# Convolution over exactly the image's blocks, instead of a padded grid with masks

### Which function is being tuned?

```python
def _gn(v, G=8, eps=1e-5):      # 8 groups of two channels, per image
    g = v.reshape(B_, G, C_ // G, H_, W_)
    m = jnp.mean(g, axis=(2, 3, 4), keepdims=True)
    s = jnp.var(g, axis=(2, 3, 4), keepdims=True)
    return ((g - m) / jnp.sqrt(s + eps)).reshape(v.shape)

# layer 0: one 3x3 kernel per image (turned by an angle found from the image), zero padding 1
x = x + conv0(_gn(x), weights_of_image)
# layer 1: 3x3 circular convolution (fft2 / ifft2 in the reference)
x = x + conv1(_gn(x), weight)
```

### What does the change do?

The input is shifted and padded where it is laid out, so that both layers compute 128 x 256 = 32768 blocks per image, 32 chunks of 1024 columns and no 33rd. A chunk is four rows of 256; a matmul's moving operand is two rows of 256 with a stride between them, in layer 0 rows of 257, in layer 1 rows of 258 (256 and a copy of the first column), and a block row below may lie in another slot. The masks in PSUM are gone. Outside the last chunk of an image, `hi1` waits for the matmuls alone and `bn_stats` and `lo1` come after it; before, it waited for `bn_stats`. In the first image VectorE takes the sums of every fourth chunk, which ScalarE took before. The norm's statistics are corrected for a constant that is now worked out by small matmuls (`means`), and the output's bias is worked out on GpSimd. The parts of the diff:

```diff
-PITCH = W // 2 + 1
-TROWS = H // 4 + 1
-FOUT = TROWS * PITCH
-FIN = (TROWS + 1) * PITCH + 1
+NROW, NCOL = H // 4, W // 2
+XROWS, XPITCH = NROW + 1, NCOL + 1
+FIN = XROWS * XPITCH
+FOUT = NROW * NCOL
 BANK = 512
 CB = 2
 CH = CB * BANK
-NFULL = FOUT // CH
-NCH = NFULL + 1
-TAIL = FOUT - NFULL * CH
-EDGE = TAIL + PITCH + 2
-ROWS_CH = 4
+ROWS_CH = CH // NCOL
+NCH = FOUT // CH
+LAST = NCH - 1
+XCH = ROWS_CH * XPITCH
+PITCH = NCOL + 2
+SLOT = ROWS_CH * PITCH
...
 def by_act(b, n):
     if b == 0:
-        return n < TAIL0
+        return n < TAIL0 and n % 4 != 3
     return n < 2 if b == 1 else 0 < n < 3
...
+MEANS_AT, MEANS_IN = {}, {}
+for _b in range(B):
+    _j = JOB0[_b * NCH + LAST]
+    _at, MEANS_IN[_b] = ((_j + 3, 0), _j + 3) if _b == 0 else ((_j + 2, 1), _j + 3) if _b == B - 1 else ((_j + 4, 0), _j + 5)
+    MEANS_AT[_at] = (_b, MEANS_IN[_b])
...
         def x1_slot(g):
-            return (g % RING) * CH
+            return (g % RING) * SLOT
+        def x1_at(g, part):
+            a = x1_slot(g)
+            return planes[:, part, a:a + SLOT].rearrange("p (r w) -> p r w", w=PITCH)[:, :, 0:NCOL]
...
+            def row_at(layer, i, n, r):
+                base = i - i % NCH
+                if layer == 0:
+                    return nat_at(i) + r * XPITCH if r < ROWS_CH or n == LAST else nat_at(i + 1)
+                return x1_slot(base + n) + r * PITCH if r < ROWS_CH else x1_slot(base + (n + 1) % NCH)
             def quarter(layer, i, n, job, k, half, kind, q, first, last):
                 whl, xhl, dj = PASSES[k]
                 rows = slice(64 * half, 64 * half + 64)
-                w = min(BANK, reads(n) - q * BANK)
-                off = q * BANK + dj + (PITCH if half != kind and kind else 0)
+                r = 2 * q + (1 if half != kind and kind else 0)
                 bank = CB * (job % SLOTS) + q
                 lhs = (wc0 if layer == 0 else wc1)[rows, (i // NCH) % 2, whl, kind, dj, :]
-                if layer == 0:
-                    planes, a = nat_at(i)
-                    a += off
-                    return nc.tensor.matmul(ps[64 * kind:64 * kind + 64, bank, 0:w], lhs, planes[rows, xhl, a:a + w],
-                                            start=first, stop=last)
-                a = x1_slot((i // NCH) * NCH + n) + off
-                done = 0
-                while done < w:
-                    z = (a + done) % RCOLS
-                    part = min(w - done, RCOLS - z)
-                    ins = nc.tensor.matmul(ps[64 * kind:64 * kind + 64, bank, done:done + part], lhs,
-                                           x1[rows, xhl, z:z + part], start=first and done == 0, stop=last and done + part == w)
-                    done += part
-                return ins
+                a, z = row_at(layer, i, n, r) + dj, row_at(layer, i, n, r + 1) + dj
+                to = ps[64 * kind:64 * kind + 64, bank, :]
+                one = planes[rows, xhl, a:a + NCOL]
+                if abs(z - a) >= STEP_MAX:
+                    nc.tensor.matmul(to[:, 0:NCOL], lhs, one, start=first, stop=False)
+                    return nc.tensor.matmul(to[:, NCOL:2 * NCOL], lhs, planes[rows, xhl, z:z + NCOL], start=False, stop=last)
+                two = bass.AP(tensor=one.tensor, offset=one.offset, ap=[one.ap[0], [z - a, 2], [1, NCOL]])
+                return nc.tensor.matmul(to.rearrange("p (r w) -> p r w", w=NCOL), lhs, two, start=first, stop=last)
...
+            def means(b, target):
+                pe.wait_ge(st_in, b + 1)
+                vacant(target)
+                to = ps[:, CB * (target % SLOTS), :]
+                own = to[:, 0:2 + 2 * GROUPS].rearrange("p (s g) -> p s g", s=2)
+                nc.tensor.matmul(own[:, :, 0:1], c("gm"), sm[:, 4:6], start=True, stop=True)
+                nc.tensor.matmul(own[:, :, 1:1 + GROUPS], c("gall").to_broadcast([P, P]), spread_in[:, :], start=True, stop=True)
+                m = nc.tensor.matmul(to[:, 18:34], wsum[:, :], shift_in[:, :], start=True, stop=True)
+                if b < B - 1:
+                    pe.wait_ge(shift_w, b + 2)
+                    m = shift_of(b + 1, to[:, 34:35])
+                m.then_inc(st_pe, 1)
...
+                if n == LAST:
+                    act.wait_ge(summed, g + 1)
+                else:
+                    act.wait_ge(pe_done, JOB0[g] + 1)
+                to, acc = x1_at(g, 0), psum_of(JOB0[g])
                 if by_act(b, n):
                     k = act_chunks(b).index(n)
-                    nc.scalar.activation(x1[:, 0, at_:at_ + CH], psum_of(JOB0[g], CH), ACT.Identity,
+                    nc.scalar.activation(to, by_rows(acc), ACT.Identity,
                                          scale=gnp[:, 5, b:b + 1], accum_out=act_sum[:, 0, k:k + 1])
-                    nc.scalar.activation(x1[:, 1, at_:at_ + CH].bitcast(BF16), psum_of(JOB0[g], CH), ACT.Square,
+                    nc.scalar.activation(planes[:, 1, at_:at_ + CH].bitcast(BF16), acc, ACT.Square,
                                          scale=gnp[:, 5, b:b + 1], accum_out=act_sum[:, 1, k:k + 1]
                                          ).then_inc(hi1_ready, 1)
                     return
-                nc.scalar.activation(x1[:, 0, at_:at_ + writes(n)], psum_of(JOB0[g], writes(n)), ACT.Identity,
-                                     scale=gnp[:, 5, b:b + 1]).then_inc(hi1_ready, 1)
+                nc.scalar.activation(to, by_rows(acc), ACT.Identity, scale=gnp[:, 5, b:b + 1]).then_inc(hi1_ready, 1)
...
             def ends(b, n):
                 pool.wait_ge(lo1_done, b * NCH + n + 1)
-                last = max([0] + [m for m in ENDS if m < n])
-                column_ends(b, (last + 1) * CH // PITCH if last else 0, TROWS if n == NFULL else (n + 1) * CH // PITCH)
+                return column_ends(b, max([0] + [m + 1 for m in ENDS if m < n]), n + 1)
...
+                for turn in range(3):
+                    products(sq, y, y)
+                    products(sq, sq, half)
+                    link(G.tensor_scalar(sq, sq, 1.5, None, ALU.add))
+                    products(y, y, sq)
+                products(mix[:, 0, :], found[:, 26:34], found[:, 1:1 + GROUPS])
+                link(G.tensor_tensor(mix[:, 0, :], mix[:, 0, :], found[:, 18:26], ALU.add))
+                products(mix[:, 0, :], mix[:, 0, :], y)
+                width = GROUPS
+                while width > 1:
+                    width //= 2
+                    link(G.tensor_tensor(mix[:, 0, 0:width], mix[:, 0, 0:width], mix[:, 0, width:2 * width], ALU.add))
+                G.tensor_scalar(bias[:, b % 2:b % 2 + 1], shift[:, b:b + 1], -1.0 / X1S, mix[:, 0, 0:1], ALU.mult, ALU.subtract
+                                ).then_inc(bias_ready, 1)
...
             def lo1(g):
-                b, n = divmod(g, NCH)
-                at_ = x1_slot(g)
                 ve.wait_ge(hi1_ready, g + 1)
-                V.scalar_tensor_tensor(x1[:, 1, at_:at_ + writes(n)], psum_of(JOB0[g], writes(n)), gnp[:, 5, b:b + 1],
-                                       x1[:, 0, at_:at_ + writes(n)], ALU.mult, ALU.subtract).then_inc(lo1_done, 1)
-            def by_columns(job, lo, rows):
-                pairs = bass.AP(tensor=psf.tensor, offset=(job % SLOTS) * CH + lo, ap=[psf.ap[0], [PITCH, rows], [1, 2]])
-                return post(V.tensor_tensor(pairs, pairs, c("pmask").unsqueeze(1).to_broadcast([P, rows, 2]), ALU.mult))
-            def one_column(job, at_, side):
-                one = psum_of(job, CH)[:, at_:at_ + 1]
-                return post(V.tensor_tensor(one, one, c("pmask")[:, side:side + 1], ALU.mult))
-            def mask(g):
-                n, job = g % NCH, JOB0[g]
-                ve.wait_ge(pe_done, job + 1)
...
-                return by_columns(job, ROWS_CH * n - 1, ROWS_CH)
...
+                V.scalar_tensor_tensor(x1_at(g, 1), by_rows(psum_of(JOB0[g])), gnp[:, 5, g // NCH:g // NCH + 1],
+                                       x1_at(g, 0), ALU.mult, ALU.subtract).then_inc(lo1_done, 1)
...
+                if n == LAST:
+                    ve.wait_ge(pe_done, JOB0[g] + 1)
+                else:
+                    ve.wait_ge(hi1_ready, g + 1)
+                acc = psum_of(JOB0[g])
+                for k in range(CB):
                     lo = max(lo for lo, _ in PARTS if lo <= n)
                     at_ = (TAIL_AT + (n - TAIL0) * CB * 6 if n >= TAIL0 else len(dve_chunks(b, lo, n)) * CB * 6) + 6 * k
-                    ins = V.bn_stats(stats[:, at_:at_ + 6], acc[:, k * BANK:min((k + 1) * BANK, writes(n))])
+                    ins = V.bn_stats(stats[:, at_:at_ + 6], acc[:, k * BANK:(k + 1) * BANK])
...
+            def shifted(b, kp):
+                k1 = post(V.scalar_tensor_tensor(shift[:, b:b + 1], gnp[:, 0, b:b + 1], -X1S, kp, ALU.mult, ALU.add))
+                after(k1)
+                return V.tensor_scalar(shift_in[:, 0:GROUPS], c("mask8"), shift[:, b:b + 1], None, ALU.mult)
...
-            def biased(b):
-                h = b * NCH
```

(118 more changed lines are left out.)

287 lines of the change are left out of this document (132 added, 155 removed).

### Where does the old version spend its time?

The page is one execution under the profiler, slowest core; times in us unless marked ns, Lnnn a source line. Parts: engine busy times, 40 slices in busy tenths (PEclk is TensorE's granted clock), DMA queues, the critical chain, the costliest instruction groups (busy, mean ns, idle before and its releaser), DMA issues.

```text
span 1745.2 us, 65186 instructions
## 1 busy us (share of the span) xinstructions
PE 1646.9 (94%) x29296; PEld 1243.0 (71%) x29296; DVE 1369.6 (78%) x2171; ACT 1179.1 (68%) x1074; POOL 133.5 (8%) x400
## 2 busy tenths in 40 slices
PE   5888888688899999999999999999999999999998
PEld 4787778565466667886688667866686667666776
DVE  5998999788988788878887878787878788878600
ACT  6888878689666666666666766676666666666444
POOL 0000000041200020002000200020002001100100
PEclk9999999899899999999999999999999999999999
DMA  9999999835366666656665666566656665665355
GB/s 383 421 422 422 422 422 421 346 105 151 101 200 207 192 199 221 204 195 204 217 200 196 205 212 204 190 210 213 203 194 207 213 202 190 212 212 192 122 201 205
DMA packets 101980, 411.65 MB, mean 236 GB/s; under 512 B 17139, under 2 KB 19688, under 8 KB 85352
## 3 DMA queue, kind: packets, MB, share of 16 engines
q1 hardware_dynamic: 100329, 407.51, 66.0%
q0 software_dynamic: 672, 0.08, 0.1%
q10 hardware_dynamic: 735, 0.37, 0.1%
HBM read 271.83 MB, written 136.07 MB: 234 GB/s over the span
## 4 chain that ended last, share of the span: by engine, by line
PE 73%; DVE 13%; issue 7%; ACT 5%; DMA 2%; DVEq 0%; ACTq 0%; SPq 0%
PE ps L502 37%; PE ps L495 33%; DVE x L790 8%; DVE x L1009 2%; ACT x L621 1%; ACT x L623 1%; DVE nat L851 1%; DMA x<-x_pix 1%; PE ps L430 1%; PE ps L431 1%; ACT x L590 1%; DVE stats L1048 1%; DMA x<-wf 1%; ACT x L576 1%; ACT nat L590 0%
## 5 line engine op out<-in xcount | busy, mean ns | idle before, releaser
L502 PE MATMUL ps<-x,wc 64*64 64x512 f16 (+2 forms) x12570 | 1155.7, 374 | 2.7 <-DVE x L1009 2.7
L495 PE MATMUL ps<-nat,wc 64*64 64x512 f16 (+1 forms) x11640 | 1120.3, 376 | 8.5 <-DVE x L1009 6.5
L502 PEld LDWEIGHTS ps<-x,wc 64*64 64x64 f16 x12570 | 682.7, 107 | 176.6 <-issue 3.1
L495 PEld LDWEIGHTS ps<-nat,wc 64*64 64x64 f16 x11640 | 641.8, 107 | 190.5 <-issue 20.5
L590 ACT ACTIVATE nat<-xin,gnp 128x1024 f16<-128x1024 f32 (+1 forms) x246 | 281.0, 1143 | 294.2 <-PE ps L495 285.5
L1009 DVE SCALAR_TENSOR_TENSOR x<-ps,gnp,x 128x1024 f16<-128x1024 f32 (+1 forms) x264 | 333.1, 1262 | 36.6 <-ACT x L623 30.0
L638 ACT ACTIVATE outb<-ps,bias 128x1024 f32<-128x1024 f32 (+1 forms) x264 | 289.5, 1096 | 68.7 <-PE ps L502 56.4
L627 ACT ACTIVATE x<-ps,gnp 128x1024 f16<-128x1024 f32 (+1 forms) x221 | 241.8, 1094 | 106.0 <-DVE stats L1048 105.8
L851 DVE SCALAR_TENSOR_TENSOR nat<-xin,gnp,nat 128x1024 f16<-128x1024 f32 (+1 forms) x246 | 309.3, 1258 | 2.0 <-ACT nat L590 1.9
L430 PE MATMUL ps<-x 128*128 128x129 f16 x2048 | 254.4, 224 | 59.0 <-DVE x L790 58.7
L790 DVE SCALAR_TENSOR_TENSOR x<-x 128x2048 bf16<-128x2048 f32 x128 | 282.9, 2281 | 19.4 <-DMA x<-wf 17.3
(11 more groups left out here) (145 smaller groups left out, 403.9 us busy)
## 6 DMA issues: line engine op xcount, KB each, us to landing
x<-x_pix SPq DMA_DIRECT2D x128, 1024.0 KB, 11.7
out<-outb SPq DMA_DIRECT2D x256, 512.0 KB, 4.1
xin<-x_tiles SPq DMA_DIRECT2D x247, 512.0 KB, 3.8
x<-x_tiles SPq DMA_DIRECT2D x9, 512.0 KB, 6.9
xin<-x_tiles SPq DMA_DIRECT2D x8, 192.5 KB, 2.4
out<-outb SPq DMA_DIRECT2D x8, 192.5 KB, 3.8
w<-taps_scratch SPq DMA_DIRECT2D x60, 8.0 KB, 2.8
w<-taps_scratch SPq DMA_DIRECT2D x30, 16.0 KB, 3.1
```

What stands on the lines that cost most here:

```text
L495: return nc.tensor.matmul(ps[64 * kind:64 * kind + 64, bank, 0:w], lhs, planes[rows, xhl, a:a + w], start=first, stop=last)
L502: ins = nc.tensor.matmul(ps[64 * kind:64 * kind + 64, bank, done:done + part], lhs, x1[rows, xhl, z:z + part], start=first and done == 0, ...
```

### How long did it take before?

| what | value |
|---|---|
| median of 3 runs | 1747.71 us (1747.27 to 1749.3) |
| span of the profiled execution | 1745.2 us |
| PE busy | 1646.9 us (94%) |
| DVE busy | 1369.6 us (78%) |
| ACT busy | 1179.1 us (68%) |
| POOL busy | 133.5 us (8%) |
| chain that ended last | PE 73%, DVE 13%, issue 7%, ACT 5%, DMA 2% |

### What happened to the run time?

The kernel takes 1730.59 us (median of 4 runs, 1728.56 to 1731.18) against 1747.49 us (1747.27 to 1749.3): 16.9 us less, a ratio of 0.99 with a 95% interval of 0.9886 to 0.9914.

The account below looks back on a forecast made before the run. The prediction took matmuls to bound the kernel from about 500 us on. It summed 1747.7 - 15.6 (short chunks) - 5 (ScalarE's period) - 3 (handover) + 1.5 (small matmuls and bias) to about 1725 us, range 1714 to 1738.

Parts of the forecast that it names:

- The matmuls bound the kernel from 500 us on: From about 500 us to the end TensorE is busy all the time, so only matmul columns count, not masks or reader order.
- Sixteen short chunks: 8 images, two layers: dropping sixteen chunks of 24 matmuls of 386 columns, 0.97 us each, saves 15.6 us.
- ScalarE's shorter period in the first image: First image: moving every fourth chunk's sums to VectorE cuts ScalarE's 3.21 us a chunk to about 2.9, returning some 5 us.
- The handover from the first image to the second: At 460 us, where masks go and a longer statistics chain comes, about 3 us should return.
- Small matmuls of the norm's means and the bias chain: Small matmuls of the means and bias chain on GpSimd cost perhaps 1 to 2 us in all, covered by four PSUM slots.
- Two-row operands as the way to a slower kernel: Strided two-row moving operands run 2.5% slower on some 1330 us of matmuls: 33 us, about 1758 us; chance of slower 0.06.

### Why was the prediction right in its total and wrong in its terms?

The forecast was 1725 us (1714 to 1738); measured were 1730.6 us. The direction and the range hold. The main cause, as three runs in a row show it: with block-sized layers and no 33rd chunk, but masks in PSUM and VectorE reading a result before ScalarE as before, the kernel took 1737.8 us (9.6 us less than 1747.4); with the masks out as well 1727.1 us (10.7 us less); with ScalarE reading PSUM first as the change has it 1730.6 us (3.5 us more). The gain has two sources of about equal size, the dropped 33rd chunks, which shorten every image, and the dropped masks, which cost only while the first image is computed alone; the new order takes some of it back.

- **The matmuls bound the kernel from 500 us on, and masks and order are off the path there.** Right. With both put back a pair of chunks, one of each layer, stayed at 5.20 us, and masks cost 0.13 us an image there (167.86 against 167.73 us).
- **Sixteen short chunks, the 33rd of each image in both layers, at 386/512 of a full pass, 15.6 us.** The price was wrong in kind. Leaving out two thirds of their matmuls changed nothing (1747.37 us), and taking those passes out of TensorE's schedule too took 1750.6 us, with TensorE's waits for VectorE from 500 to 1740 us at 11.0 us instead of 1.5 us. The columns weren't the cost. TensorE works with the two row halves of its array nine steps of the schedule apart; a short chunk takes six steps in each beside the other half's 512 columns, and a whole PSUM slot with its chain on ScalarE and VectorE. What paid was the removal of the whole chunk, in every engine: the block-sized layout with masks and order kept gained 9.6 us, net of its own costs below. The traces bear this out as a balance for one image. Before, an image took 169.3 us, which is 32 pairs of 5.190 us and 3.26 us for the short pair and one small matmul; after, 167.65 us, which is 32 pairs of 5.203 us and 1.15 us, mostly the four small matmuls. Twelve steps of 0.216 us for each of 8 images would be 20.8 us gross, an estimate; two-row operands and small matmuls take back about 0.3 and 0.7 us of the 2.6 us an image, which leaves 1.6 us of the 1.7 us between the two kernels. So the gross price of 15.6 us, 1.95 us an image, was if anything too low, and what it lacked were the costs set against it.
- **ScalarE's shorter period in the first image, 5 us.** Wrong. The average time between ScalarE's chunks did fall from 3.21 to 2.95 us, but giving all the sums back to ScalarE cost only 0.7 us, which can't be told from nothing (1730.70 to 1732.51 against 1728.56 to 1731.18 us). VectorE was busy 58.21 of 60 us there: the work had moved to an engine as loaded as the first.
- **The handover from the first image to the second, with the masks gone, 3 us.** The mechanism was named, but put at the handover alone, and its size missed. In the first image layer 0 runs alone, and VectorE needs some 2.7 us a chunk in the layout of the kernel after where TensorE needs 2.6 us; a mask adds 0.2 us to that, about 6.2 us for the image's 31 by estimate, and gives ScalarE a reason to wait in VectorE's queue. Masks cost 10.7 us there; in the kernel before they were not tried alone. In the traces 10.3 us of it lie before the first output of layer 1 (487.15 us with them, 476.87 us without), and 6.0 us are there already at the end of the last matmul ahead of the handover (464.30 against 458.28 us).
- **The order of the PSUM readers.** The prediction gave it no term. It costs 3.5 us by the medians: with VectorE's statistics first and no masks the kernel took 1727.1 us. In the profiled executions, 2.2 us apart, it shows at the handover: TensorE reaches it 0.87 us later with ScalarE first, waits 4.4 us instead of 3.2 us for the inputs of the small matmuls, and then issues these at a lower granted clock, 0.81 us more. Why VectorE is late there was not taken apart further.
- **Small matmuls of the norm's means and the bias chain, 1 to 2 us, covered by four PSUM slots.** Undersized, and the cover was wrong. A second set of the small matmuls cost 9.2 us, since no matmul of a convolution starts meanwhile; one set lasts 0.98 us an image, where the kernel before spent 0.31 us. Slots cover a wait for another engine, not TensorE's own time. The bias chain on GpSimd cost nothing that shows: ScalarE waited 11.0 us in all for a bias from VectorE before, and never for one after.
- **Two-row operands as the way to a slower kernel, by 2.5%.** No row stood behind the 2.5%. The sign is right and the size a tenth of it: 0.2% a pair, 2.5 us in all when put alone into the kernel before.

So the total came out near partly by luck. Summed up, the layout was put at 15.6 us less 1 to 2 us of costs and gave 9.6 us; ScalarE's period was put at 5 us and gave next to nothing; masks and order together were put at 3 us and gave 7.2 us. The misses partly cancel, and 5.6 us are left.

### What carries over to other kernels?

A ragged last tile costs its places in the schedule and its turn through the buffers, not its columns: here thinning it gained nothing (1747.37 us), and removing it from all engines gained 9.6 us. Look for what an operation costs in the stretch where its engine has no room, even if that stretch is a tenth of the run: the masks cost about 1 us in 1250 us and some 10 us in the first 120 us of the convolution. Full-array float32 matmuls between quadrant matmuls are paid in full, about 0.24 us each with 1 to 16 columns, so put their columns into as few of them as possible.

### What did the runs show of the hardware?

- A moving operand of two rows of 256 (fp16) streams nearly like one run of 512: 5.200 against 5.190 us for 24 places of a pass, 0.4 ns a place.
- A place of a pass, four 64x64 matmuls side by side with 512 columns, lasts 5.190/24 = 0.2163 us at the full granted clock. The Trainium skill gives 518 cycles at 2.4 GHz as the isolated gap between matmuls of 512 columns in "Back-to-back issue gap" of "TensorE: Matmul & The Clock Gate", which is 0.2158 us; the trace agrees, for four of them at once.
- A pass of 386 columns in one half, beside 512 in the other, costs as much as a full one, as the unchanged time without two thirds of them shows (1747.37 against 1747.44 us).
- TensorE's granted clock fell at the first handover. In the kernel before, TensorE had waited 2.30 us ahead of 459.34 us and 2.65 us ahead of 475.80 us, and the clock was 0.75, 0.77 and 0.89 in the three stretches of 10 us from 460 us, and 1.00 from 490 us on. In the kernel after it had waited 4.42 us once, and the clock was 0.66 from 460 to 470 us and 1.00 from there on. These values lie between the two levels of 1.2 and 2.4 GHz since a stretch holds both: the small matmuls start 0.44 us apart there, against some 0.22 us at 627 us.
